# Attention and experts on eight cores: a third pair of rope buffers, K's low part of the first half moved behind the rope of the second half, and a reordered prologue

### Which function is being tuned?

```python
xn = layernorm(x)                                   # x: 4 x 1024 x 256
q, k, v = (split_heads(xn @ W) for W in (Wq, Wk, Wv))   # 16 heads of 64
q, k = apply_rope(q), apply_rope(k)
sim  = einsum('bid,bjd->bij', q, k) * scale         # causal
attn = softmax(where(causal, sim, -inf))
a    = merge_heads(attn @ v) @ Wo + bo
# experts: 32 experts, each takes its top 8 tokens
probs = softmax(xn @ gate_w.T + gate_b, axis=-2); vals, idx = top_k(probs, 8)
merged = einsum('bked,bke->bed', xn[idx], vals)
o = [gelu([merged, 1] @ w1), 1] @ w2                # 257 -> 1024 -> 256, per expert
f = scatter_add(o * vals)
return x + a + f
```

### Which lines change?

Three swap and rotation buffers stand where there were two, and the waits ahead of a rope follow from the buffer it takes. K's low part of the first half is no longer made at g = 4 but at the next g = 0, behind the rope of the second half and behind `turn`; the low part of the weights is made at g = 2. In the prologue ScalarE takes Q ahead of the rest, VectorE makes the rope of K's second half and K's low part earlier, the shuffle of the next K comes ahead of the shift, and one fill comes behind the first maxima. In `part` the experts' bias is added last.

```diff
+ROTS = 3
...
+LOW_AT = {}
+for _s, _ws in sorted(SPLIT_AT.items()):
+    LOW_AT.setdefault((_s[0], 2), []).extend(_ws)
...
-        swap = sb("swap", [P128, 2, BANK])
-        rot = sb("rot", [P128, 2, BANK])
+        swap = sb("swap", [P128, ROTS, BANK])
+        rot = sb("rot", [P128, ROTS, BANK])
...
+        def rope_buffer(r):
+            return sum(y not in IN_EXPS for y in range(r)) % ROTS
+
+        def ropes_over(r):
+            same = [y for y in range(r) if y not in IN_EXPS and rope_buffer(y) == rope_buffer(r)]
+            return same[-1] + 1 if same else 0
...
             high(("k", 0, 0))
             act.wait_ge(w_lo, 3)
             load_weights(("qk", 2))
-            keep_values(("v", 0, 2))
...
-            again(("k", 0, 0))
-            keep_values(("v", 0, 4))
             high(("q", 0, 0))
             again(("q", 0, 0))
+            keep_values(("v", 0, 2))
+            keep_values(("v", 0, 4))
+            again(("k", 0, 0))
...
                     if f in ROPE:
                         high(f)
+                        if s == 1:
+                            exp(P, g)
                         again(f)
-                if s == 1:
-                    exp(P, g)
...
             gate_scale()
+            rope(("k", 0, 1))
             dve.wait_ge(gates_crossed, 1)
...
-            rope(("k", 0, 1))
+            low(("k", 0, 0))
             dve.wait_ge(mg_done, 1)
...
-            low(("k", 0, 0))
...
+            shuffle(("k", 1, 0))
             shared(("shift", 0))
-            rope(("k", 1, 0))
+            times_cos(("k", 1, 0))
             rope(("q", 1, 0))
...
-                for f in fills:
-                    rope(f) if f in ROPE else None
+                if not (P and not g):
+                    for f in fills:
+                        rope(f) if f in ROPE else None
...
-                for f in fills_before(s)[-1:] if P or g != 1 else []:
+                for f in fills_before(s)[-1:] if (P or g != 1) and g < SETS - 1 else []:
                     if f in ROPE and f[0] == "k":
                         low(f)
+                if P and not g:
+                    for f in fills:
+                        rope(f) if f in ROPE else None
...
                 if (P, g) in TURN_AT:
                     turn(TURN_AT[P, g])
-                for w in SPLIT_AT.get((P, g), []):
+                for f in fills_before(s - 1)[-1:] if P and not g else []:
+                    if f in ROPE and f[0] == "k":
+                        low(f)
+                for w in LOW_AT.get((P, g), []):
                     weights_low(w)
...
+                a = 0
+                for P in range(PART_PAIRS):
+                    for o, hw in ((high_part(t), 0), (high_part(t), 1), (low_part(t), 0)):
+                        pe.matmul(bank, o[:, P, :], woh[:, hw, P, :], start=(a == 0), stop=False)
+                        a += 1
+                if not t:
                     pe.wait_ge(moe_read, GROUPS + 1)
                     pe.wait_ge(own_kept, 1)
-                pe.matmul(bank, own_gates[:, t * P128:(t + 1) * P128], oe[:, :], start=True, stop=False)
...
+                pe.matmul(bank, own_gates[:, t * P128:(t + 1) * P128], oe[:, :], start=False, stop=True).then_inc(part_done, 1)
...
-            fill(FIRST_FILLS[8])
             pe.wait_ge(cos_done, FIRST_ROPES)
             for m in range(SETS):
                 for x in FIRST_SHARED[2 * m:2 * m + 2]:
                     shared(x)
+                if m == 0:
+                    fill(FIRST_FILLS[8])
                 quantum(FIRST_QUANTA[m // 2], m % 2)
```

More of the change, by code:

```diff
@@ L99 @@
         if _w and _w[1] < (PAIRS if _w[0] == "qk" else PAIRS // 2):
-            SPLIT_AT.setdefault(max(_s, (0, 1)), []).append(_w)
+            SPLIT_AT.setdefault(max(_s, (0, 2)), []).append(_w)
 WEIGHTS += [w for s in STEPS for w in SPLIT_AT.get(s, [])]
 SPLIT = {w: n for n, w in enumerate(WEIGHTS)}
+LOW_AT = {}
+for _s, _ws in sorted(SPLIT_AT.items()):
+    LOW_AT.setdefault((_s[0], 2), []).extend(_ws)
 QUANTA = []
@@ L387, in attend @@
         IN_EXPS = (FIRST_ROPES - 1, ROPE["k", 1, 1])
+        def rope_buffer(r):
[3 more added lines that the diff above has]
+            return same[-1] + 1 if same else 0
         def swap_of(r):
-            return PT[:, r // 4, 0, :] if r in IN_EXPS else swap[:, r % 2, :]
+            return PT[:, r // 4, 0, :] if r in IN_EXPS else swap[:, rope_buffer(r), :]
         def rot_of(r):
-            return PT[:, r // 4, 1, :] if r in IN_EXPS else rot[:, r % 2, :]
+            return PT[:, r // 4, 1, :] if r in IN_EXPS else rot[:, rope_buffer(r), :]
         def fill_bank(f):
@@ L604, in exp @@
                     act.wait_ge(k_low, KROPE["k", 1, 1] + 1)
+                    act.wait_ge(again_done, ROPE["k", 1, 1] + 1)
                 if g and 4 * P + g - 1 >= PTS:
@@ L748, in _ @@
                     weights_high(w)
-                for w in SPLIT_AT.get(STEPS[s - 1], []) if s else []:
+                for w in LOW_AT.get(STEPS[s - 1], []) if s else []:
                     if (w[0], w[1] + 1) in SPLIT:
@@ L825, in weights_low, with shuffle, times_cos @@
                 dve.tensor_tensor(dst[:, 1, :, :], raw[:, :, :], dst[:, 0, :, :].bitcast(F32), ALU.subtract).then_inc(w_lo, 1)
+            def shuffle(f):
+                dve.wait_ge(fill_done, FILL[f] + 1)
+                dve.stream_shuffle(swap_of(ROPE[f]), fill_bank(f), [i ^ 1 for i in range(32)]).then_inc(swapped, 1)
+            def times_cos(f):
+                r = ROPE[f]
+                dve.wait_ge(fill_done, FILL[f] + 1)
+                dve.tensor_tensor(shaped(rot_of(r), f), shaped(fill_bank(f), f), table(cos, f), ALU.mult).then_inc(cos_done, 1)
             def rope(f):
                 r = ROPE[f]
-                dve.wait_ge(fill_done, FILL[f] + 1)
                 if r >= FIRST_ROPES and r not in IN_EXPS:
-                    dve.wait_ge(again_done, r - 1)
-                    fs = list(ROPE)[:max(r - 1, FIRST_ROPES)]
+                    dve.wait_ge(again_done, ropes_over(r))
+                    fs = list(ROPE)[:ropes_over(r)]
                     dve.wait_ge(k_low, sum(x[0] == "k" for x in fs))
                     dve.wait_ge(q_low, sum(x[0] == "q" for x in fs))
-                dve.stream_shuffle(swap_of(r), fill_bank(f), [i ^ 1 for i in range(32)]).then_inc(swapped, 1)
-                dve.tensor_tensor(shaped(rot_of(r), f), shaped(fill_bank(f), f), table(cos, f), ALU.mult).then_inc(cos_done, 1)
+                shuffle(f)
+                times_cos(f)
             def low(f):
@@ L1002, in _ @@
             dve.wait_ge(q_low, 1)
+            dve.wait_ge(again_done, 3)
+            dve.wait_ge(k_low, 1)
+            shuffle(("k", 1, 0))
             shared(("shift", 0))
-            rope(("k", 1, 0))
+            times_cos(("k", 1, 0))
             rope(("q", 1, 0))
@@ L1176, in shared @@
                     pe.wait_ge(hi_done, ROPE[f] + 1)
-                    pe.wait_ge(again_done, ROPE["q", pair, 0] + 1)
+                    pe.wait_ge(again_done, ROPE["q", pair, 0] + (pair > 0))
                     pe.wait_ge(k_low, KROPE["k", pair, int(m >= 3)] + 1)
```

### What did one profiled run look like?

How to read it: one execution, slowest core, us unless ns; L and a number is a source line. 1 busy time by engine, 2 the same in 40 slices (tenths; PEclk the granted TensorE clock), 3 DMA queues, 4 the chain that set the end, 5 groups by cost and what they waited for, 6 DMA issues and landing times.

```text
span 296.1 us, 6399 instructions; the slowest of 8 cores (290.8 to 296.1 us)
## 1 busy us (share of the span) xinstructions
PE 277.9 (94%) x2344; PEld 187.1 (63%) x2344; DVE 211.2 (71%) x430; ACT 170.9 (58%) x264; POOL 187.8 (63%) x153
## 2 busy tenths in 40 slices
PE   7698998789999999999999999999999999899996
PEld 7587744456547754676467756765576567546865
DVE  1579678765687678786967786968695858536564
ACT  4377994943775278626872677465755655824320
POOL 3008673963877397837793689549854975794560
PEclk9999999979999999999999999999999999999999
DMA  6826999999789988999998988898889799960002
GB/s 122 296 80 207 289 346 324 329 346 342 269 283 280 298 271 286 287 332 340 357 282 271 332 280 291 235 329 283 252 270 292 287 263 299 240 236 2 2 0 71
DMA packets 13710, 75.52 MB, mean 255 GB/s; under 512 B 1776, under 2 KB 2928, under 8 KB 5360
## 3 DMA queue, kind: packets, MB, share of 16 engines
q1 hardware_dynamic: 11376, 70.00, 73.4%
q10 hardware_dynamic: 2304, 5.11, 5.9%
HBM read 74.58 MB, written 0.52 MB: 254 GB/s over the span
## 4 chain that ended last, share of the span: by engine, by line
PE 48%; POOL 15%; DMA 13%; ACT 9%; issue 7%; DVE 6%; ACTq 0%; DVEq 0%; POOLq 0%
PE pX L1229 11%; DMA ring<-in_w 9%; POOL acc L494 7%; PE pM L1181 7%; PE pO L1244 6%; PE pF L1117 6%; PE pA L1156 4%; PE pB L1156 4%; DMA v_raw<-in_wv 3%; POOL rot L475 3%; POOL swap L472 3%; PE pF L1129 3%; POOL OT L480 2%; ACT PT L609 2%; PE pF L1283 1%
## 5 line engine op out<-in xcount | busy, mean ns | idle before, releaser
L494 POOL TENSOR_TENSOR acc<-acc,PT 128x896 f32<-128x896 f32 (+6 forms) x56 | 75.9, 1355 | 55.3 <-ACT PT L609 53.3
L859 DVE CUSTOM_DVE_ANT_0 pM<-pM,mask 128x256 f32<-128x256 f32 (+1 forms) x60 | 33.7, 561 | 30.4 <-PE pM L1181 30.2
L472 POOL TENSOR_TENSOR swap<-swap,sin 128x512 f32<-128x512 f32 x22 | 28.2, 1281 | 23.7 <-DVE swap L835 23.7
L1181 PE MATMUL pM<-K,Q 128*128 128x256 f32 (+1 forms) x105 | 35.5, 385 | 2.3 <-DVE parts L859 0.8
L362 DVE TENSOR_TENSOR K<-rot,K 64x512 fp32r<-64x512 f32 x28 | 36.8, 1315 | 1.0 <-ACT K L619 0.4
L609 ACT ACTIVATE PT<-pA 128x1024 f32<-128x1024 f32 (+1 forms) x16 | 14.7, 920 | 34.9 <-PE pA L1161 34.8
L1129 PE MATMUL pF<-xT,wqk 128*128 128x512 f32 x126 | 33.8, 404 | 0.4
L1229 PE MATMUL pX<-ring,hm 128*32 128x256 f32 x512 | 31.8, 383 | 2.2 <-DMA ring<-in_w 2.2
L609 ACT ACTIVATE PT<-pB 128x1024 f32<-128x1024 f32 (+1 forms) x16 | 14.7, 919 | 31.8 <-PE pB L1161 31.6
L475 POOL TENSOR_TENSOR rot<-rot,swap 128x512 f32<-128x512 f32 x22 | 31.1, 1413 | 1.7
L1244 PE MATMUL pO<-PT,V 128*64 128x448 f32 (+6 forms) x224 | 32.2, 403 | 0.0
(11 more groups left out here) (199 smaller groups left out, 503.0 us busy)
## 6 DMA issues: line engine op xcount, KB each, us to landing
ring<-in_w SPq DMA_DIRECT2D x62, 1024.0 KB, 9.2
qk_raw<-in_wqk ACTq DMA_DIRECT2D x7, 256.0 KB, 4.4
v_raw<-in_wv ACTq DMA_DIRECT2D x4, 256.0 KB, 8.1
V<-in_w SPq DMA_DIRECT2D x1, 1024.0 KB, 18.7
acc<-in_w SPq DMA_DIRECT2D x1, 1024.0 KB, 20.8
xn<-in_wo ACTq DMA_DIRECT2D x1, 1024.0 KB, 13.6
xn<-in_xp SPq DMA_DIRECT2D x2, 256.0 KB, 5.7
xn<-in_xp ACTq DMA_DIRECT2D x2, 256.0 KB, 6.0
```

The source lines that it names most:

```text
L472: pool.tensor_tensor(turned, turned, table(sin, f), ALU.mult).then_inc(sin_done, 1)
L494: pool.tensor_tensor(a, a, exps_of(P, g)[:, :, at:at + tile_width(j)], ALU.add).then_inc(acc_done, 1)
L859: op = dve.tensor_tensor_reduce(scores, scores, mask[:, BANK - w:BANK], -1.0, -USED, ALU.add, ALU.min, dst)
L1181: mm = pe.matmul(bank[:, at:at + w], Q1[:, pair % 2, h, i * P128:(i + 1) * P128], K1[:, pair % 2, h, k0:k0 + w], start=True, stop=True)
```

### How fast was the old version?

| | |
|---|---|
| time, median of 3 | 297.72 us (297.46 to 298.21) |
| the profiled execution | 297.91 us, span of its slowest core (core 1) 296.1 us |
| TensorE busy (x2344 matmuls) | 277.9 us, 94% |
| VectorE busy | 211.2 us, 71% |
| GpSimd busy | 187.8 us, 63% |
| ScalarE busy | 170.9 us, 58% |
| chain that ended last | TensorE 48%, GpSimd 15%, DMA 13%, ScalarE 9%, issue 7%, VectorE 6% |
| HBM | 254 GB/s over the span |

### What happened to the run time?

The kernel now needs 8.7% more time.

The changed kernel takes 324.86 us in the median (323.72 to 324.96), beside 297.97 us for the kernel before in the same job: a ratio of 1.087, 95% interval 1.0817 to 1.0922. It is 27 us slower, where 307.8 us were forecast.

The account below looks back on a forecast made before the run. TensorE was taken to bound the kernel, busy 39.56 of 40 us in the middle pairs. 297.7 + 12 - 0.6 - 0.5, less about 1 for late loads, was given as 307.8 us, range 302.0 to 311.5.

Parts of the forecast that it names:

- One half of the mechanism: K's low part stands behind VectorE's turn, which waits for TensorE's transposes; the maxima start at about 121.0 instead of 118.9.
- The wait's term: New wait of TensorE ahead of the maxima in pairs 1 to 6: about 2.0 us per pair, about 12 us.
- 1.4 us of saved waits: The six transposes no longer wait for the rope: 1.4 us in all, already counted in the transposes' end at 117.6.
- undisturbed ones: VectorE's two subtractions for K's low part without GpSimd beside them: 2.1 to 2.6 us, making the loss 7 to 9 us.
- The step that failed: The sum for the six pairs: about 12 us of new wait, with no term for TensorE's clock.
- The credits: Gains set against the new wait: transposes 1.4 us (already counted in it), bias 0.6, prologue 0.5, late loads about 1.
- 0.6 us from the bias added last: In part, the experts' bias behind the eighteen products can save the 0.6 us wait ahead of part 0.
- 0.5 us from the prologue: New prologue order, early shuffle and third buffers bring the first pair forward one or two us; 0.5 us counted.
- 1 us from loads no longer waited for: Late loads that a slower TensorE no longer waits for: about 1 us less.
- The strongest way to the other side: VectorE has the low part ready before the values product ends, so no new wait: 295.0 us; faster given 0.08.

### Why was the prediction wrong?

- **Main cause.** K's low part of the first half was put behind VectorE's copy of the transposed experts' rows, which waits for TensorE; TensorE then waits for the low part. That move alone, made in the kernel before with the third buffers that it needs, took 324.82 us, a ratio of 1.0851 to the kernel before, where the whole change came to 1.087; with it alone taken back, the rest of the change came to 0.9989 (0.9959 to 1.0019). With the low part ahead of the copy instead, still behind the rope, the changed kernel came to 1.0021 (0.9985 to 1.0058). Of the 27 us, 16.5 are the wait itself and 12.2 slower matmuls, mostly behind it; other waits gave 1.7 back.
- **One half of the mechanism was forecast: a new wait of TensorE in each of six pairs,** because the low part stands behind VectorE's copy. It is there: 16.5 us in six waits.
- **The wait's term was too small.** It was set at 2.0 us a pair, 12 us in all, after crediting 1.4 us of saved waits; it measured 2.75 us a pair on average, 16.5 us. In one pair (the maxima at 127.81 us), from the transposes' end to the maxima took 3.90 us (0.29 to the end of the copy, 3.47 for the two subtractions, 0.14 to the start), where 3.4 us had been counted from subtractions of 3.13 us. Two such subtractions took 1.51 us a little later, when GpSimd ended its own sums 0.27 us into them; the forecast had put undisturbed ones at 2.1 to 2.6. The Trainium skill, "SBUF — State Buffer", section "🔬 SBUF: two separate sides", says that a VectorE instruction with two inputs from SBUF and a GpSimd one that reads SBUF exclude each other at a shared pair of ports, for a whole instruction at a time. The two durations fit that, but no run here took GpSimd's work away, so the cause of the 3.47 us is not shown.
- **The step that failed: the slower clock was left out of the sum.** The forecast added the waits as idle time alone and put nothing for the matmuls behind them. But behind the six waits TensorE ran at its lower level for a while: in one of them, after 2.9 us of nothing, the granted clock was 0.64 on average over the next 4.8 us, and eight matmuls that take 1.41 us at full clock took 2.02. Over the whole run the same 2344 matmuls took 290.1 us instead of 277.9, 12.2 us more. With ten useless products of the identity in each wait the clock stayed up and the ratio came from 1.087 to 1.0527, about 10 us, with the low part as late as before. The Trainium skill, "TensorE: Matmul & The Clock Gate", section "What's actually happening", says that "the default state is throttled, and activity releases the throttle"; the trace agrees, 1.00 ahead of the wait, 0.64 behind it, 1.00 with the wait filled.
- **The trace of before had a case of it.** There TensorE waited 1.93 us for a load until 60.43 us, and the eight values products behind it took 1.98 us, where the same eight take 1.09 us in a later pair; from 60 to 80 us the mean granted clock was 0.91. The forecast counted load waits in that stretch and left the clock out.

```profile
60.43 1.07 PE L1229 MATMUL pX<-ring,hm 128*32 128x256 f32 x16 [1.93 <-DMA ring<-in_w]
...
61.94 1.98 PE L1244 MATMUL pO<-PT,V 128*64 128x448 f32 x8
...
124.51 1.09 PE L1244 MATMUL pO<-PT,V 128*64 128x448 f32 x8
```

```profile
60.00:80.00 20.00, 18.79 (x155) 11.98 (x155) 11.78 (x29) 9.07 (x14) 12.75 (x10) 0.91 0.93 320
```

- **The credits counted waits that went, and not those that came.** Counted were 1.4 us from transposes that no longer wait, 0.6 us from the bias added last, 0.5 us from the prologue and 1 us from loads no longer waited for. In the changed kernel the waits of the transposes and of the bias did go, and those for ring loads fell from 3.3 to 1.2 us; but those for VectorE's reductions of the maxima in the first pair rose from 0.8 to 2.9 us, and all waits other than the new one came to 1.7 us less. With the low part back in its place the rest of the change gained nothing that can be measured. The transposes' wait went there too, but the maxima behind them then waited 1.8 us in five waits for ScalarE's copy of the sums. In the kernel before that copy had already ended last, at 118.86 us, with the values product done at 118.81 and the maxima at 118.91; so the transposes had not set their start.

```profile
118.28 0.58 ACT L659 ACTIVATE rcp<-pM 128x512 f32<-128x512 f32 x1
...
118.91 0.30 PEld L1181 LDWEIGHTS pM<-K,Q 128*128 128x128 f32 x2 [0.98 <-ACT rcp L659]
```

- **Small slips in the sum.** 121.0 less 118.9 is 2.1 us a pair and not 2.0; the terms as written add up to 307.6 us and not 307.8; and the prologue stands at 0.5 us in the sum and at 0.7 in the way to the other side. Together they are far smaller than the 12.2 us left out.
- **The strongest way to the other side** was that the low part would be ready before the values product ends. In that pair it came 2.75 us behind it (127.67 against 124.92).

In sum, on the slowest cores, from the span of 296.1 us: 16.5 us of new waits, 12.2 us of slower matmuls, and about -1.7 us from the other waits that went and came, give 323.1 us. The forecast had 12, nothing, and -2.1 for these three.

### What carries over to other kernels?

A step that another engine waits for is not put behind one that itself waits for that engine, however idle its own engine looks; ahead of that wait the same step fitted into the idle time at no cost that could be measured here (ratio 1.0021). Where TensorE is full, a new wait can be priced twice: the time it stands, and the matmuls behind it at the slower clock, here some three quarters of the wait again (12.2 us for 16.5); whether the second price falls due is read from the granted clock behind the wait. Before a wait is counted as a gain, look at what ends last at the next instruction behind it: here another wait stood there, as long.

### What did the runs show of the hardware that was not expected?

Six stops of TensorE, five of 2.9 us and one of 2.0, some 35 us apart in an engine that was otherwise full, each lowered the granted clock on the slowest core, in the stop or just behind it, and the busy time of the same matmuls rose by 12.2 us. The length alone does not decide it: over all eight cores the clock fell at 46 of the 48 stops. On core 6 it was 1.00 from 90 to 95 us, behind a stop of 2.90 us, and the eight matmuls of the scores took 1.41 us; on core 1 it was 1.00 from 196 to 201 us, behind one of 2.02. What set these two apart stays open. With the low part ahead of the copy, stops of about 0.4 us in the same places (2.3 us in six waits) lowered nothing: busy 278.7 us, clock 1.00 from 120 to 160 us. Products of the identity, 2.50 us of them in each stop, kept it up as well as useful work.
